# Where a gate product, a split of a 7x7 depthwise convolution and two weight loads are moved in a two-stage vision and mixture-of-experts kernel

### What is the reference?

```python
# x: (2, 256, 32, 32) f32
x = x + L0_conv(ln_c(x))        # 3x3 depthwise, LN, gelu, 25-tap deformable sum, 256x256 out
t = tokens(x)                   # 2048 x 256
t = t + L0_ffn(ln_t(t))         # 8 experts 256-1024-256, top 2, gate = t @ gate_w.T
x = image(t)
x = x + L1_conv(ln_c(x))
t = tokens(x)
t = t + L1_ffn(ln_t(t))         # as L0_ffn, with biases and gelu
return image(t)

def L1_conv(x):
    fused = conv1x1(x, w_in, b_in)              # 512 channels
    pwa, abc = fused[:, :64], fused[:, 64:]
    dw = depthwise7x7(abc) + dw_b               # 448 channels
    h = pwa * dw[:, :64]
    h = conv1x1(h, pw0) * dw[:, 64:192]
    h = conv1x1(h, pw1) * dw[:, 192:]
    return conv1x1(h, w_out, b_out)
```

### What does the change do?

In the deformable stage, the input's gate product leaves its place before the second channel norm. It is made behind the last two offset tiles, in spare columns of their banks, and VectorE adds it from there. In the 7x7 stage, VectorE takes units 0 and 6 whole, one operation a tap, and the last three kernel rows (21 taps) of half (5, 1); TensorE takes ten halves, of the tenth only the first four kernel rows (7 of 14 steps), and VectorE adds the two partial sums. Six of the eight `pw1` products stand before that tenth half. The second stage's gate product moves from behind the convolution in between the transposes ahead of it. The weights of experts 3 and 2 are loaded during the convolution, the other six in their old place. The diff, cut to its core:

```diff
 EW = KC * HID + KH * C
 K7, T7 = 7, 49
 UNITS = 7
-DVE_HALVES = (((0, 0), (0, 1)), ((6, 0), (6, 1), (5, 1)))
+DVE_UNITS = (0, 6)
+SPLIT_U, SPLIT_HF = 5, 1
 
 DVE_PARTS = 2
-PE_HALVES = tuple((u, hf) for u in range(1, 6) for hf in range(2) if (u, hf) != (5, 1))
+PE_HALVES = tuple((u, hf) for u in range(1, 6) for hf in range(2))
 PE_UNITS = (1, 2, 3, 4, 5)
 SH, CQ = 4, 32
 NCQ = P // CQ
...
 NG = NT // GT
 IDB = 64
 GATE1_AFTER = (3, 1)
-GATE1_TAP = 30
+GATE1_TAP = 34
+PW1_ORDER = ((0, 0), (0, 1), (0, 2), (0, 3), (1, 2), (1, 3), (1, 0), (1, 1))
 PW1_BANKS = (6, 7, 2, 3, 4, 5, 0, 6)
+PW1_EARLY = 6
 NEG = -1.0e30
 
 
...
                                              gback[a * W:(a + 1) * W, qt, :, k, m_]).then_inc(s_gback, 16)
 
             def expert_weights(m):
-                for e in range(E):
-                    if m == 1 and e == E - 1:
-                        sp.wait_ge(s_wo, NT)
+                for e in range(E) if m == 0 else (3, 2, 0, 1, 4, 5, 6, 7):
+                    if m == 1:
+                        if e == 3:
+                            sp.wait_ge(s_h0, 1)
+                        elif e == 2:
+                            sp.wait_ge(s_cps, len(PE_HALVES) - 2)
+                            sp.wait_ge(s_p0, NCK)
+                        elif e == 0:
+                            sp.wait_ge(s_h2, 2 * NCK)
+                        elif e == E - 1:
+                            sp.wait_ge(s_wo, NT)
                     sp.dma_start(arena[:, e * EW:(e + 1) * EW], experts[m][e]).then_inc(s_w, 16)
                 if m == 0:
 
...
                 for g in range(NCQ):
                     for sh in range(SH):
                         sp.dma_start(stack[i % 2][sh * CQ:(sh + 1) * CQ, g], csrc[g * CQ:(g + 1) * CQ, u, sh:sh + SROWS]).then_inc(s_stack[i % 2], 16)
-            sp.wait_ge(s_h2, 2 * NCK)
+            sp.wait_ge(s_stack[1], 16 * NCQ * SH * 2)
+            sp.wait_ge(s_stack[0], 16 * NCQ * SH * 3)
             expert_weights(1)
 
             ov = out.rearrange("n (k p) s -> k p n s", p=P)
...
             ins.then_inc(s_xct, 1)
             act.wait_ge(s_gw, 2)
             nc.scalar.activation(wpart("out_w").rearrange("p (k o) -> p k o", k=KC)[:, :, C:], PS[:, 5, 0:KC * E].rearrange("p (k e) -> p k e", k=KC), ACT.Copy)
-            nc.scalar.activation(gate_q[:, KC * E:(KC + 2) * E], PS[:, 5, KC * E:(KC + 2) * E], ACT.Copy)
-            nc.scalar.activation(prep_logits, PS[:, 5, P:2 * P], ACT.Copy).then_inc(s_gwo, 1)
+            nc.scalar.activation(gate_q[:, KC * E:(KC + 2) * E], PS[:, 5, KC * E:(KC + 2) * E], ACT.Copy).then_inc(s_gwo, 1)
             channel_norm(1, x1)
             dw = wpart("dw").rearrange("p (k v) -> p k v", k=KC)
             for q in range(NQ):
...
                 act.wait_ge(s_ct, i + 1)
                 nc.scalar.activation(xT2[:, :, 2 * i * P:2 * (i + 1) * P].rearrange("p k (t n) -> p t k n", t=2),
                                      PS[:, i % 4, :].rearrange("p (t k n) -> p t k n", t=2, k=KC), ACT.Copy).then_inc(s_cto, 1)
+            act.wait_ge(s_gw, 5)
+            nc.scalar.activation(prep_logits, PS[:, 7, 0:P], ACT.Copy).then_inc(s_gwo, 1)
             act.wait_ge(s_wc, 32)
             b_in = cpart("b_in")
             rows = lambda a: a.rearrange("p (y x) -> p y x", x=W)
...
                     u = 0 if o == 1 else 2 * o - 3 + q // 2
                     nc.scalar.activation(csrc[:, u, PADC + y0:PADC + y0 + H // 2, PADC:PADC + W], rows(src), ACT.Identity,
                                          bias=b_in[:, o:o + 1]).then_inc(s_cfo, 1)
-            for i, (u, hf) in enumerate(PE_HALVES):
+            for i, (u, hf) in enumerate(PE_HALVES[:-1]):
                 act.wait_ge(s_cps, i + 1)
                 nc.scalar.activation(cdst[:, u, hf * CK:(hf + 1) * CK], PS[:, i % 2, :], ACT.Identity, bias=cpart("dw_b")[:, u:u + 1]).then_inc(s_cpo, 1)
 
...
                 link(V.tensor_tensor(rt[0], raw_logits, prep_logits, ALU.add))
                 link(V.tensor_tensor(rt[0], rt[0], mean_part, ALU.subtract))
 
-            link(V.tensor_tensor(per_e(prep_logits), per_e(prep_logits), over_t(gate_bias), ALU.add))
+            link(V.tensor_tensor(prep_logits.rearrange("p (b t e) -> p b t e", b=2, e=E), PS[:, 6:8, OM:OM + P // 2].rearrange("p b (t e) -> p b t e", e=E),
+                                 gate_bias.unsqueeze(1).unsqueeze(1).broadcast_to([P, 2, NT // 2, E]), ALU.add))
             for g in range(NG + 1):
                 if g < NG:
                     for t in tiles_of(g):
...
             dwc, dwb = cpart("dw").rearrange("p (u s) -> p u s", u=DVE_PARTS), cpart("dw_b")
             taps7 = [(3, 3)] + [(a, b) for a in range(K7) for b in range(K7) if (a, b) != (3, 3)]
             HB = H // 2
-            n = 0
-            for part, halves in enumerate(DVE_HALVES):
+            for part, u in enumerate(DVE_UNITS):
                 dve.wait_ge(s_cfo, FUSED_TILES.index((1, 1) if part == 0 else (4, NCK - 1)) + 1)
+                iv = csrc[:, u, PADC:PADC + H, PADC:PADC + W]
+                ov = cdst[:, u].rearrange("p (y x) -> p y x", y=H)
                 for ti, (ky, kx) in enumerate(taps7):
                     w = dwc[:, part, K7 * ky + kx:K7 * ky + kx + 1]
                     if part == 1 and ti == GATE1_TAP:
...
                             dve.wait_ge(s_p0, q + 1)
                             o = cdst[:, 1 + q // 2, (q % 2) * CK:(q % 2 + 1) * CK]
                             V.scalar_tensor_tensor(o, PS[:, 2 + q, :], cpart("pw0_b"), o, ALU.add, ALU.mult).then_inc(s_h1, 1)
-                    for u, hf in halves:
-                        iv = csrc[:, u, PADC:PADC + H, PADC:PADC + W]
-                        ov = cdst[:, u].rearrange("p (y x) -> p y x", y=H)
-                        y0, y1 = max(HB * hf, 3 - ky), min(HB * (hf + 1), H - ky + 3)
-                        x0, x1_ = max(0, 3 - kx), W - max(0, kx - 3)
-                        if ti == 0:
-                            V.tensor_scalar(ov[:, y0:y1], iv[:, y0:y1], w, dwb[:, u:u + 1], ALU.mult, ALU.add).then_inc(s_cv, 1)
-                        else:
-                            dve.wait_ge(s_cv, n - len(halves) + 1)
-                            o = ov[:, y0:y1, x0:x1_]
-                            V.scalar_tensor_tensor(o, iv[:, y0 + ky - 3:y1 + ky - 3, x0 + kx - 3:x1_ + kx - 3], w, o,
-                                                   ALU.mult, ALU.add).then_inc(s_cv, 1)
-                        n += 1
+                    y0, y1 = max(0, 3 - ky), min(H, H - ky + 3)
+                    x0, x1_ = max(0, 3 - kx), W - max(0, kx - 3)
+                    if ti == 0:
+                        V.tensor_scalar(ov, iv, w, dwb[:, u:u + 1], ALU.mult, ALU.add).then_inc(s_cv, 1)
+                    else:
+                        dve.wait_ge(s_cv, part * T7 + ti)
+                        o = ov[:, y0:y1, x0:x1_]
+                        V.scalar_tensor_tensor(o, iv[:, y0 + ky - 3:y1 + ky - 3, x0 + kx - 3:x1_ + kx - 3], w, o,
+                                               ALU.mult, ALU.add).then_inc(s_cv, 1)
+                dve.wait_ge(s_cv, (part + 1) * T7)
                 if part == 0:
                     dve.wait_ge(s_cfo, len(FUSED_TILES))
-                    dve.wait_ge(s_cv, n)
                     V.tensor_tensor(cdst[:, 0], cdst[:, 0], pwa, ALU.mult).then_inc(s_h0, 1)
-            dve.wait_ge(s_cv, n)
-            dve.wait_ge(s_cpo, len(PE_HALVES))
-            dve.wait_ge(s_p1, 1)
-            V.tensor_tensor(per_e(mean_part), over_e(mv3[:, :, 0]), over_t(gate_sum), ALU.mult)
-            link(V.tensor_tensor(per_e(prep_logits), per_e(PS[:, 1, 0:P]), over_e(std16), ALU.mult))
-            link(V.tensor_tensor(prep_logits, prep_logits, mean_part, ALU.add))
-            link(V.tensor_tensor(per_e(prep_logits), per_e(prep_logits), over_t(gate_bias), ALU.add))
-            for i in range(2 * NCK):
-                k, q = i // NCK, i % NCK
-                dve.wait_ge(s_p1, i + 2)
+            part_sum = cdst[:, 0, 0:CK]
+            rest = part_sum.rearrange("p (y x) -> p y x", x=W)
+            n = 0
+            for ky in range(SH, K7):
+                for kx in range(K7):
+                    w = dwc[:, 1, K7 * ky + kx:K7 * ky + kx + 1]
+                    if n == 0:
+                        V.tensor_scalar(rest, csrc[:, SPLIT_U, HB + ky:H + ky, kx:kx + W], w, dwb[:, SPLIT_U:SPLIT_U + 1],
+                                        ALU.mult, ALU.add).then_inc(s_cl, 1)
+                    else:
+                        dve.wait_ge(s_cl, n)
+                        x0, x1_ = max(0, 3 - kx), W - max(0, kx - 3)
+                        o = rest[:, 0:H - ky + 3 - HB, x0:x1_]
+                        V.scalar_tensor_tensor(o, csrc[:, SPLIT_U, HB + ky:H + PADC, kx + x0:kx + x1_], w, o, ALU.mult, ALU.add).then_inc(s_cl, 1)
+                    n += 1
+            for i, (k, q) in enumerate(PW1_ORDER):
+                if i == 0:
+                    dve.wait_ge(s_cpo, len(PE_HALVES) - 2)
```

(74 more changed lines are left out.)

### Where does the old version spend its time?

One profiled execution on the slowest core, in us unless ns is written; L12 is line 12 of the kernel. 1 busy time (PEld: TensorE's weight loads), 2 busy tenths in 40 slices (PEclk: granted clock), 3 DMA queues, 4 the chain that ended last, 5 costly groups with the idle time before them and its releaser, 6 DMA issues.

```text
span 1240.2 us, 19393 instructions
## 1 busy us (share of the span) xinstructions
PE 1031.3 (83%) x6670; PEld 831.8 (67%) x6671; DVE 527.8 (43%) x909; ACT 303.0 (24%) x745; POOL 339.1 (27%) x416
## 2 busy tenths in 40 slices
PE   7988527788629999999992799996539999999992
PEld 5667225677528999999992322234439999999982
DVE  2923897898750000000006599999740000000004
ACT  2324021100402112111112510000614344344331
POOL 4050058880003333333322500000012333333320
PEclk8966858989859999999996899996759999999995
DMA  3029600000975444544533345610975455445525
GB/s 132 0 50 163 119 1 1 1 1 1 403 323 191 182 173 180 192 173 173 190 110 144 74 109 111 137 27 7 414 310 192 173 187 188 170 177 193 179 98 207
DMA packets 32561, 181.68 MB, mean 146 GB/s; under 512 B 6689, under 2 KB 8865, under 8 KB 19489
## 3 DMA queue, kind: packets, MB, share of 16 engines
q1 hardware_dynamic: 24456, 155.00, 37.2%
q0 software_dynamic: 7920, 25.70, 6.2%
q10 hardware_dynamic: 144, 0.44, 0.1%
HBM read 58.55 MB, written 16.52 MB: 61 GB/s over the span
## 4 chain that ended last, share of the span: by engine, by line
PE 60%; DVE 21%; POOL 8%; DMA 6%; ACT 2%; issue 2%; SPq 0%; DVEq 0%; POOLq 0%; ACTq 0%
PE PS L1394 22%; PE PS L1405 22%; DVE arena L1187 12%; POOL shared L463 3%; POOL blocks L466 3%; DMA arena<-in_ex 3%; PE PS L1343 2%; DVE tokens L1146 2%; PE PS L1254 2%; PE PS L1247 2%; PE PS L1498 1%; PE PS L1385 1%; PE PS L1355 1%; PE PS L1277 1%; PE PS L1329 1%
## 5 line engine op out<-in xcount | busy, mean ns | idle before, releaser
L1394 PEld LDWEIGHTS PS<-blocks,tokens 128*128 128x128 f32 x2496 | 295.6, 195 | 11.2 <-issue 5.8
L1394 PE MATMUL PS<-blocks,tokens 128*128 128x128 f32 x2496 | 296.6, 278 | 6.2 <-DMA tokens<-arena 4.6
L1405 PE MATMUL PS<-arena,blocks 128*128 x1248 | 282.6, 379 | 1.8 <-DVE blocks L1131 0.9
L1405 PEld LDWEIGHTS PS<-arena,blocks 128*128 128x128 f32 x1248 | 231.0, 190 | 30.7 <-issue 2.5
L1187 DVE SCALAR_TENSOR_TENSOR arena<-arena,shared 128x480 f32<-128x480 f32 (+12 forms) x240 | 155.0, 718 | 0.0
L1129 DVE COPY blocks<-PS 128x256 f32<-128x256 f32 x39 | 16.6, 424 | 280.4 <-PE PS L1405 280.4
L1131 DVE TENSOR_TENSOR blocks<-PS,tokens 128x256 f32<-128x256 f32 x39 | 16.6, 425 | 280.0 <-PE PS L1405 280.0
L1343 PE MATMUL PS<-ctab,tokens 128*128 128x128 f32 x800 | 108.2, 289 | 31.2 <-ACT tokens L619 19.3
L1343 PEld LDWEIGHTS PS<-ctab,tokens 128*128 128x128 f32 x800 | 93.2, 148 | 46.4 <-DVE tokens L915 36.0
L915 DVE TENSOR_TENSOR tokens<-arena,PS 128x1024 f32<-128x1024 f32 x96 | 109.4, 1210 | 8.2 <-ACT PS L613 5.9
L491 POOL DMA_INDIRECT y_d<-blocks,cur_s x78 | 78.1, 1001 | 60.7 <-POOL cur_s L507 59.1
(11 more groups left out here) (236 smaller groups left out, 1039.4 us busy)
## 6 DMA issues: line engine op xcount, KB each, us to landing
tokens<-arena SPq DMA_DIRECT2D x78, 1024.0 KB, 4.7
arena<-in_ex SPq DMA_DIRECT2D x16, 2048.0 KB, 23.7
arena<-arena SPq DMA_DIRECT2D x80, 171.0 KB, 3.8
arena<-y_d SPq DMA_DIRECT2D x16, 512.0 KB, 7.1
arena<-arena SPq DMA_DIRECT2D x8, 600.0 KB, 12.3
th_d<-tokens POOLq DMA_DIRECT2D x2, 2048.0 KB, 14.9
arena<-arena SPq DMA_DIRECT2D x8, 320.0 KB, 9.8
arena<-arena SPq DMA_DIRECT2D x8, 300.0 KB, 9.8
```

The lines of the kernel that those rows point to most:

```text
L1394: ins = T.matmul(PS[:, 1 + 2 * buf + j // 4, (j % 4) * P:(j % 4 + 1) * P], w1cur[buf][:, k * HID + j * P:k * HID + (j + 1) * P], xT[:, k], ...
L1405: ins = T.matmul(PS[:, 5, 0:C], hT[buf][:, j], arena[:, bass.ds(e * EW + (KC * HID + j * C), C)], start=(j == 0), stop=(j == KH - 1))
```

### How fast was the old version?

| what | us |
|---|---|
| median of 3 runs | 1234.0 (1231.82 to 1242.08) |
| the profiled execution's own time | 1242.04 |
| its span | 1240.2 |
| TensorE matmul, busy | 1031.3 (83%) |
| VectorE, busy | 527.8 (43%) |
| mean granted TensorE clock | 0.888 of full speed |

### What happened to the run time?

The edit saved 1.3% of the run time.

The changed kernel takes 1221.62 us, median of 4 runs (1218.12 to 1224.15); the kernel before, run beside it, takes 1235.43 us (1231.82 to 1242.08). The medians lie 13.8 us apart. The ratio estimated from the runs is 0.9866 with a 95% interval of 0.9826 to 0.9907: 16.5 us gained on 1235.43, with 11.5 to 21.5 possible, where 30 us were forecast. On the 1234.0 us that the prediction started from this is 1217.5 us, just inside the range of 1192 to 1219.

The account below looks back on a forecast made before the run. Limits: TensorE's chain of waits in the first stage; VectorE, then TensorE, in the 7x7 stage; the weights' transfer, then routing, behind it. Gains of 13, 13, 3 and 1 us sum to 30: 1204 us predicted, range 1192 to 1219.

Parts of the forecast that it names:

- The first stage, forecast 13 us: Before the second channel norm: moving the input's gate product off TensorE's chain starts the norm about 14 us earlier, 13 gained.
- The 7x7 stage, forecast 13 us net: 7x7 stage: VectorE needs some 26 us less, TensorE becomes the limit, ending about 853 instead of 866.6; 13 us gained.
- VectorE at 1.2 us a whole tap: 7x7 stage: a whole tap costs about 1.2 us, so 98 make 118 us and the 21 small ones 14.
- TensorE as the new limit: 7x7 stage: with VectorE needing some 26 us less, TensorE bounds the stage, which ends at about 853 us.
- about 3.5 us of gate products between the last transposes: Ahead of the 7x7 convolution: the second stage's moved gate product adds only about 3.5 us to TensorE's time.
- The nine halves, the six early products, the tenth half and the sums behind it: 7x7 stage: nine halves end at 834.28; then half of 12.3 us, 6 us of products, 2 us of sum and gatings.
- The weights, forecast 3 us: Before the second expert stage: two experts fewer take the transfer off the chain; about 3 us gained, routing then ends last.
- 1 us for a warmer output projection: Output projection behind the 7x7 stage: running warmer, it may give 1 us.
- The forecast's way to slower: Whole taps cost two halves, 1.5 us, and the moved gate product holds offsets 14 us: 1241 us; slower by over 1%: 0.02.

### Why the gain came out at half of the forecast

The change gained 1.3% (ratio 0.9866, 0.9826 to 0.9907) where 30 us, 2.4%, were forecast. The main cause of what it gained is the first stage: with that part alone the kernel took 1220.83 us against 1236.71 (ratio 0.9864), as much as the whole change. The main cause of what it did not gain is the second stage's gate product, now made between the transposes: it lengthened the way into the 7x7 stage by 14.2 us, and the convolution's 15.1 us went there.

*The first stage, forecast 13 us: right in its mechanism.* The forecast took the product off the chain in front of the channel norm and gave it room behind the last offset tiles. From the copy of the turned weights to the norm it took 19.2 us before and 4.95 after, so 14.2 us left the chain, and the moved product ended 2 us before its banks were read. With this part alone 16.8 us were measured, 13.2 to 20.3 by the interval. (The product's "64 small matmuls" are 32, each in two records; the time read from the row is right.)

*The 7x7 stage, forecast 13 us net: the step that failed.* The forecast had VectorE at 1.2 us a whole tap and TensorE as the new limit. Both came: 1.207 us a tap, VectorE done at 833.2, and the tenth half ending at 839.8. From the first fused matmul to the output projection the time fell from 173.7 to 158.5 us. The term that failed is "about 3.5 us of gate products between the last transposes"; the way from the last normalise to the fused projection grew by 14.2 us instead. All 64 records of the product took 10.7 us in the kernel before, so 3.5 us can only hold if the products of the earlier tiles run while TensorE waits for the normalise, and only the last few stand in the way. But each product needs its transposed pair copied out of the bank, and ScalarE issues all eight copies behind its last normalise. The kernel's order of ScalarE's work says so in plain sight. ScalarE's timeline of the changed kernel (L648 the deviation of a group, L654 the normalise, L750 the copies):

```profile
660.90 0.30 ACT L648 ACTIVATE std<-mv,ctab 128x4 f32<-128x4 f32 x1 [3.07 <-DVE mv L997]
661.16 4.04 ACT L654 ACTIVATE tokens<-tokens,nb,rs 128x256 f32<-128x256 f32 x8
665.10 1.06 ACT L750 ACTIVATE tokens<-PS 128x512 f32<-128x512 f32 x2
```

and TensorE's (L1399 the transposes, L1334 the gate product):

```profile
652.48 1.97 PE L1399 MATMUL PS<-ctab,tokens 128*128 128x128 f32 x8 [17.86 <-ACT tokens L654]
665.73 1.87 PE L1334 MATMUL PS<-gate_q,tokens 128*128 128x8 f32 x8 [11.28 <-ACT tokens L750]
```

The first two pairs are transposed by 654.45; their copies come at 665.10, 10.65 us later, and TensorE stands idle 11.28 us for them. The Trainium skill, "TensorE: Matmul & The Clock Gate", Part 1, says that ScalarE's queue is strictly first in, first out. The trace agrees: within these 10.65 us ScalarE itself stood idle 3.07 us for VectorE's statistics of the next group, with the copies ready behind. TensorE kept the program's order too: the next two pairs, which in the kernel before were transposed ahead of the last normalise, waited behind the first product. In the kernel before (L1367 the transposes, L1455 the fused projection):

```profile
681.10 1.97 PE L1367 MATMUL PS<-ctab,tokens 128*128 128x128 f32 x8 [3.44 <-ACT tokens L642]
...
693.00 28.04 PE L1455 MATMUL PS<-tokens,shared 128*64 128x512 f32 x80 [0.69 <-ACT tokens L738]
```

All 16 tiles' products and six pairs of transposes thus came after the last normalise, where the kernel before had four pairs of transposes: 18.8 us against 4.6.

The rest of the stage's forecast can be followed term by term. Its terms add up to 851.9 us, not 853, so 14.7 us and not 13 stood in its own sum. The product's place cost 10.7 us more than its 3.5. The fused projection took 30.8 us where it took 28.0, at a granted clock of 0.91 in place of 1.00. The nine halves, the six early products, the tenth half and the sums behind it came within 0.4 us of their terms together. That leaves 0.9 us net. The slower fused projection is not the product's doing: without the product it still took 30.5 us at 0.92. All four profiled executions with the changed 7x7 stage show 29.6 to 30.8 us, the two with the old one 28.0; why stays open.

Two runs show that this, and nothing behind it, is the price. With the copies issued group by group, and every product still made, the stretch was 9.8 us and the kernel took 1212.04 us (ratio 0.9789). With the second stage's product left out, the stretch was 5.0 us and the kernel took 1204.45 us (ratio 0.9716), 35 us less than before, though with that product's work missing. From the fused projection to the output projection it took 158.1 us then, as in the changed kernel (158.5), so nothing behind took the gain back.

*The weights, forecast 3 us, and 1 us for a warmer output projection: right in what ends last, near in size by luck.* Routing, and then the gather of the first tokens, is what ends last; the two early experts take the transfer off the chain and no more. The first expert matmul came 51.5 us after the output projection's first, 54.7 before: 3.2 us for both terms. But the output projection alone became 3.0 us shorter:

```profile
842.57 14.54 PE L1549 MATMUL PS<-shared,arena 128*128 128x264 f32 x64 [0.84 <-DVE arena L1234]
```

Before, the same 64 records took 17.50 us at a granted 0.83, now 14.54 at 1.00, and routing gave its indices 43.8 us after the projection's start instead of 46.7. With the projection as slow as before, the stretch would have taken some 54.4 us (an estimate: 51.5 + 2.9), hardly less than the 54.7. With all eight experts loaded late in the changed kernel the first expert matmul came after 56.9 us, and the kernel took 1227.42 us (ratio 0.9902): there the shorter projection brought nothing, as the transfer ended last.

*The forecast's way to slower*, that a whole tap costs 1.5 us as two halves do and that the moved first-stage product holds up the offsets, was not met: a whole tap cost 1.207 us, and the offsets were not held up.

What stays open: 16.8 us of the first stage, 0.9 net of the 7x7 stage and 3.2 of the way from there to the experts make 21, and the ratio shows 16.5. The interval (11.5 to 21.5) just holds the sum, and no run here tells whether the difference is more than scatter.

### What carries over to other kernels?

Work put "into an idle stretch" of one engine runs there only if its inputs are released in that stretch: read the program order of the engine that releases them, not only the idle time of the engine that gets the work. A waiting instruction put between others holds all that follow in its queue; here it also cost the two pairs of transposes that had run ahead. And when a transfer ends only 2.6 us behind the next chain, shortening it is worth about that distance, plus what the next chain itself gains, and not its own length.

### What did the runs show of the hardware that was not expected?

The granted clock of TensorE in the stretch of products and transposes was 0.50, the lower of its two levels (1.2 GHz), though its records cover 18.27 of 18.30 us. Before the stretch TensorE had stood idle but for 1.97 of 29.70 us. The busy time of each engine in two windows of the changed kernel (PE, PEld, DVE, ACT, POOL, then the granted clock):

```profile
636.00:665.70 29.70, 1.97 (x8) 1.57 (x8) 21.24 (x72) 9.99 (x23) 3.87 (x5) 0.50 0.36 140
665.70:684.00 18.30, 18.27 (x90) 18.25 (x90) 0.00 (x0) 4.05 (x7) 2.47 (x3) 0.50 0.00 1
```

The moved work also took longer: its 64 records took 12.6 us of the chain (most often eight in 1.51), where the same product behind the convolution took 10.7 us in the kernel before, at a granted 0.66.

The clock in the first stage's second channel norm differs from one execution to the next, whatever the change. From the norm's first matmul to the first offset tile it took 30.7 us in the profile before at a granted 0.67; 26.9 in the changed kernel at 0.80 and 27.5 with the first stage's part alone at 0.75; but 30.6 at 0.67 with the second stage's product left out and 30.8 at 0.68 with all weights loaded late, which have the changed kernel's first stage. From the copy of the turned weights to GpSimd's first mask step the execution without the second stage's product gained 14.5 us on the profile before, the removed 14.2 and hardly more. About 5 of the 19.2 us by which the two profiles differ in that stage, offset tiles included, are thus the execution's and not the change's, and one pair of profiles overstates the gain.
